# Factor transposes inside the expert stage, staging off GpSimd, v loaded early, and the second output sum on VectorE

### Which function is being tuned?

```python
def ref(x, Wq, bq, Wk, bk, Wv, bv, Wo, bo, Wg, bg, We, be):   # x: (4, 2048, 256), H = 128, 8 experts, top 2
    xn = layernorm(x)
    Q, K, V = xn @ Wq.T + bq, xn @ Wk.T + bk, xn @ Wv.T + bv
    def step(carry, qkv):                       # scan over the 2048 tokens, A0 = I, M0 = 0
        A, M = carry
        q, k, v = qkv
        s_t = sum(k * q)
        u = k / (norm(k) + EPS)
        Au = A @ u
        denom = 1.0 + sum(u * Au)
        A = A - outer(Au, Au) / denom
        M = M + outer(v, s_t * Au / denom)
        return (A, M), M @ q
    attn = scan(step, Q, K, V) @ Wo.T + bo
    gate = softmax(xn @ Wg + bg)
    top2 = the two largest gates of each token, divided by their sum
    ffn = sum over the two experts e of top2[e] * (xn @ We[e].T + be[e])
    return x + attn + ffn
```

### Which lines change?

The 33 transposes of the factors are issued in three parts after the expert pairs 23, 24 and 25 of each pass, all into pYa, and VectorE evicts them and stages the first two YT. In the loop of panels ScalarE stages YT and VectorE makes LT, both of which GpSimd did; in the output stage ScalarE stages YT, in the same buffers as before it. v is loaded straight into the free half of GR during the expert pairs 10 to 25 of the second pass, one chunk a pair, and is no longer loaded in the output stage. GpSimd adds only the first ys to x; VectorE adds the second ys to the projection as it evicts it, which frees pOut, and then adds GpSimd's sum. The diff, cut to its core:

```diff
@@ -116,6 +116,9 @@
     ROW = D + 2
     SLOTS = 8
     BIG = 8388608.0
+    Y_PARTS = ((0, 10), (10, 21), (21, 32))
+    Y_AFTER = 23
+    V_AFTER = SLOTS + 2
 
     x_v = x.rearrange("b (k p) d -> k p b d", p=P)
     out_v = out.rearrange("b (k p) d -> k p b d", p=P)
...
@@ -625,13 +628,13 @@
                     j = 2 * (n % PAIRS) + t
                     at = sp.value_load(table[j:j + 1, r:r + 1], min_val=0, max_val=E * CAP + (SPARE - 1) * P)
                     sp.dma_start(xs[slot][:, t], rows[r][bass.ds(at, P), :]).then_inc(xs_loaded[slot], 16)
-
-
-            sp.wait_ge(v_stored[0], 16 * K // 2)
-            sp.wait_ge(v_stored[1], 16 * K // 2)
-
-            def load_v(k, par):
-                sp.dma_start(vin[par][:], v_dram[k]).then_inc(v_loaded[par], 16)
+                k = n - PAIRS - V_AFTER
+                if k == 0:
+                    sp.wait_ge(v_stored[0], 16 * K // 2)
+                    sp.wait_ge(v_stored[1], 16 * K // 2)
+                    sp.wait_ge(blocks_gathered, 2 * NJ)
+                if 0 <= k < K:
+                    sp.dma_start(GR[:, grp(k), 0:P], v_dram[k]).then_inc(v_loaded, 16)
 
             def load_x_again(k, par):
                 sp.dma_start(xin[par][:], x_v[k]).then_inc(in_loaded[par], 16)
...
@@ -645,18 +648,14 @@
                 sp.dma_start(out_v[k], obuf[par][:]).then_inc(out_stored[par], 16)
 
             for k in range(2):
-                load_v(k, k)
                 load_x_again(k, k)
             for s in range(SLOTS):
                 sp.wait_ge(ys_sent[s], RANKS * PAIRS // SLOTS * 32)
-            sp.wait_ge(y_full, 3 * NJ)
+            sp.wait_ge(y_full, len(Y_PARTS) * NJ)
             load_ys(0, 0)
             load_ys(1, 1)
             for k in range(K):
                 par = k % 2
-                if k + 2 < K:
-                    sp.wait_ge(vs_ready, k + 1)
-                    load_v(k + 2, par)
                 store_out(k, par)
                 if k + 2 < K:
                     load_ys(k + 2, par)
...
@@ -877,68 +872,15 @@
             for j in range(NJ):
                 if j:
                     pool.wait_ge(panel_full, j * K)
-                    pool.wait_ge(update_full, j * K)
-                last = j == NJ - 1
-                for par in range(0 if last else 2):
-
+                for par in range(2):
                     gp.tensor_copy(YT[par][:], ident[:].unsqueeze(1).broadcast_to([P, B, P])).then_inc(yt_blank, 1)
-                    st.done(gp.memset(LT[par][:], 0.0))
+                    if j == 0:
+                        gp.memset(LT[par][:], 0.0).then_inc(lt_blank, 1)
                 for n in range(j * PAIRS, (j + 1) * PAIRS):
                     send_back(n)
 
-                if last:
-                    break
-                st.wait()
-                for s in range(SLOTS):
-                    pool.wait_ge(ys_sent[s], ((j + 1) * PAIRS + SLOTS - 1 - s) // SLOTS * 32)
-                pool.wait_ge(yt_ready, 2 * j * K + 4)
-                pool.wait_ge(y_rd_kept, 2 * (j + 1))
-
-                def stage_yt(g, par):
-                    for h in range(2):
-                        rows = block_rows(j, h)
-                        gp.tensor_copy(YT[par][rows, :, rows], YTs[rows, grp(g), :]).then_inc(yt_ready, 1)
-                        pool.wait_ge(yt_ready, g * 2 + (2 * j * K + h + 1))
-
-                def make_lt(g, par):
-                    pool.wait_ge(panel_kept, g + (j * K + 1))
-                    for h in range(2):
-                        rows = block_rows(j, h)
-                        cols = block_rows(j + 1, h)
-                        gp.tensor_tensor(LT[par][rows, :, cols], GR[rows, grp(g), cols],
-                                                RDall[rows, grp(g)].unsqueeze(2).broadcast_to([BLK, B, BLK]),
-                                                ALU.mult).then_inc(lt_ready, 1)
-                        pool.wait_ge(lt_ready, g * 2 + (2 * j * K + h + 1))
-
-                def step(g, par):
-                    pool.wait_ge(panel_full, g + (j * K + 1))
-                    stage_yt(g + 2, par)
-                    if not (isinstance(g, int) and g < 2):
-                        pool.wait_ge(update_full, g + (j * K - 1))
-                    make_lt(g, par)
-
-                step(0, 0)
-                step(1, 1)
-                with pool.Fori(1, K // 2 - 1) as i:
-                    for par in range(2):
-                        step(i * 2 + par, par)
-                for g in (K - 2, K - 1):
-                    pool.wait_ge(update_full, g + j * K - 1)
-                    make_lt(g, g % 2)
-
-
-            for s in range(SLOTS):
-                pool.wait_ge(ys_sent[s], RANKS * PAIRS // SLOTS * 32)
-            pool.wait_ge(yt_ready, 2 * (NJ - 1) * K + 4)
-
-            def stage_yt4(g, par, done):
-                pool.wait_ge(w_full, done)
-                for h in range(2):
-                    rows = block_rows(NJ - 1, h)
-                    gp.tensor_copy(YT4[par][rows, :, rows], YTs4[rows, grp(g), :]).then_inc(yt_ready, 1)
-
-                    pool.wait_ge(yt_ready, g * 2 + (2 * (NJ - 1) * K + h + 1))
-
+
+            pool.wait_ge(ys_full, RANKS * PAIRS)
             st.done(gp.memset(upper[:], 1.0))
             st.done(gp.memset(gst[:], 0.0))
             st.wait()
...
@@ -952,8 +894,6 @@
 
             def add_in(k, par, i):
                 pool.wait_ge(in_loaded[par], i * 48 + 48)
-                st.done(gp.tensor_tensor(yin[0][par][:], yin[0][par][:], yin[1][par][:], ALU.add))
-                st.wait()
                 gp.tensor_tensor(xin[par][:], xin[par][:], yin[0][par][:], ALU.add).then_inc(in_summed, 1)
 
             pool.wait_ge(gates_split, 1)
...
@@ -1104,42 +1043,31 @@
                     if n + 1 < (j + 1) * PAIRS:
                         keep_xs(n + 1)
                     weigh(n)
-                last = j == NJ - 1
-                if last:
-
-                    act.wait_ge(ys_full, RANKS * PAIRS)
-                    for par in range(2):
-                        copy(YT4[par][:], ident[:].unsqueeze(1).broadcast_to([P, B, P])).then_inc(yt4_set, 1)
-                yts = YTs4 if last else YTs
-
-                act.wait_ge(y_full, 3 * j + 2)
-                for h in range(2):
-                    rows = slice(HALF * h + BLK * j, HALF * h + BLK * (j + 1))
-                    ins = copy(yts[rows, :, 0:BLK // 2].rearrange("c p i -> c i p"),
-                               pYb[0:BLK, :, h * HALF:(h + 1) * HALF])
-                ins.then_inc(y_kept, 1)
-
-                act.wait_ge(y_kept, j + 1)
-                act.wait_ge(y_rd_kept, 2 * (j + 1))
-                if last:
-                    act.wait_ge(yt4_set, 2)
-                else:
-                    act.wait_ge(yt_blank, 2 * (j + 1))
-                for g in range(2):
-                    for h in range(2):
-                        rows = slice(HALF * h + BLK * j, HALF * h + BLK * (j + 1))
-                        copy((YT4 if last else YT)[g][rows, :, rows], yts[rows, grp(g), :]).then_inc(yt_ready, 1)
-
-                if last:
+                if j == NJ - 1:
                     break
+                act.wait_ge(yt_ready, 2 * j * K + 4)
 
                 def keep_panel(g):
                     act.wait_ge(panel_full, g + (j * K + 1))
                     copy(GR[:, grp(g), BLK * (j + 1):2 * P], pP[:, :, BLK * (j + 1):2 * P]).then_inc(panel_kept, 1)
 
-                with act.Fori(0, K) as g:
-                    keep_panel(g)
-
+                def stage_yt(g, par):
+                    for h in range(2):
+                        copy(YT[par][y_rows(j, h), :, y_rows(j, h)], YTs[y_rows(j, h), grp(g), :]).then_inc(yt_ready, 1)
+
+                with act.Fori(0, K // 2 - 1) as i:
+                    for par in range(2):
+                        keep_panel(i * 2 + par)
+                        stage_yt(i * 2 + par + 2, par)
+                keep_panel(K - 2)
+                keep_panel(K - 1)
+
+            act.wait_ge(yt_ready, 2 * (NJ - 1) * K + 4)
+
+            def stage_yt4(k, par):
+                for h in range(2):
+                    rows64 = y_rows(NJ - 1, h)
+                    copy(YT[par][rows64, :, rows64], YTs[rows64, grp(k), :]).then_inc(yt_ready, 1)
 
             def keep_w(k, par, done):
                 act.wait_ge(w_full, k + 1)
...
@@ -1178,13 +1108,17 @@
                 keep_m(k)
                 if within(k + 2, K):
                     keep_w(k + 2, par, k + 1)
+                if within(k + 4, K):
+                    stage_yt4(k + 4, par)
                 keep_gt(k + 1)
 
             step(0, 0)
             step(1, 1)
-            with act.Fori(1, K // 2 - 1) as i:
+            with act.Fori(1, K // 2 - 2) as i:
                 for par in range(2):
                     step(i * 2 + par, par)
+            step(K - 4, 0)
+            step(K - 3, 1)
             step(K - 2, 0)
             keep_ot(K - 1)
 
...
@@ -1524,42 +1456,64 @@
```

(134 more changed lines are left out.)

### What did one profiled run look like?

The page is one execution under the profiler, slowest core; times in us unless marked ns, Lnnn a source line. Parts: engine busy times, 40 slices in busy tenths (PEclk is TensorE's granted clock), DMA queues, the critical chain, the costliest instruction groups (busy, mean ns, idle before and its releaser), DMA issues. The chain is left out here.

```text
span 799.3 us, 16619 instructions
## 1 busy us (share of the span) xinstructions
PE 714.6 (89%) x5389; PEld 603.1 (75%) x5389; DVE 496.8 (62%) x1150; ACT 409.6 (51%) x920; POOL 476.8 (60%) x547
## 2 busy tenths in 40 slices
PE   6889889969999998999998896998998986999994
PEld 3666656658997997898876675987775766999994
DVE  4887777698649469866799402332997003566663
ACT  4777768657579539950254544220454544333331
POOL 3004777497788888101377775440577774687785
PEclk9999999989999999999699999997899998999999
DMA  9502653302222540000466675000266674899996
GB/s 287 204 27 86 180 179 127 105 22 104 90 88 81 163 110 2 2 2 14 115 190 185 200 205 153 1 0 1 94 180 181 212 235 145 256 289 320 320 310 199
DMA packets 90750, 113.24 MB, mean 142 GB/s; under 512 B 8908, under 2 KB 79160, under 8 KB 90424
## 3 DMA queue, kind: packets, MB, share of 16 engines
q1 hardware_dynamic: 76856, 74.43, 31.8%
q0 software_dynamic: 13824, 37.91, 13.2%
HBM read 59.71 MB, written 52.59 MB: 140 GB/s over the span
## 5 line engine op out<-in xcount | busy, mean ns | idle before, releaser
L873 POOL DMA_INDIRECT ys<-xs x144 | 149.6, 1039 | 77.7 <-ACT xs L977 43.6
L1802 PE MATMUL pYb<-we_sb,xsT 128*128 x576 | 149.6, 400 | 6.0 <-issue 3.9
L728 POOL DMA_INDIRECT rows<-ring,place x128 | 126.5, 988 | 45.4 <-issue 43.8
L1802 PEld LDWEIGHTS pYb<-we_sb,xsT 128*128 128x128 f32 x576 | 102.0, 194 | 35.4 <-issue 25.1
L977 ACT ACTIVATE xs<-pYb,xs 128x256 f32<-128x256 f32 x144 | 60.4, 471 | 89.0 <-PE pYb L1802 89.0
L1624 PE MATMUL qb<-wq,qx 128*128 128x392 f32 x256 | 92.0, 509 | 5.8 <-DVE qkv L1234 5.8
L1436 DVE SCALAR_TENSOR_TENSOR Vr<-bank,twoI 128x512 f16<-128x512 f32 x123 | 74.8, 681 | 12.5 <-PE bank L1722 12.4
L1624 PEld LDWEIGHTS qb<-wq,qx 128*128 128x128 f32 x256 | 48.6, 198 | 40.6 <-issue 9.9
L977 ACT ACTIVATE xsT<-pYb 128x512 f32<-128x512 f32 x72 | 43.0, 597 | 56.1 <-PE pYb L1790 56.0
L977 ACT ACTIVATE Xr<-bank 128x512 f16<-128x512 f32 x100 | 56.8, 612 | 14.1 <-PE bank L1735 11.9
L1735 PE MATMUL bank<-Vr,Xr 128*128 128x128 f16 x492 | 50.2, 223 | 6.9 <-DVE Vr L1436 6.9
(11 more groups left out here) (248 smaller groups left out, 1643.5 us busy)
## 6 DMA issues: line engine op xcount, KB each, us to landing
xs<-rows SPq DMA_DIRECT2D x144, 129.0 KB, 2.4
yin<-ys SPq DMA_DIRECT2D x32, 512.0 KB, 5.6
ring<-in_x SPq DMA_DIRECT2D x16, 512.0 KB, 8.7
xin<-in_x SPq DMA_DIRECT2D x16, 512.0 KB, 6.5
out<-obuf SPq DMA_DIRECT2D x16, 512.0 KB, 3.4
v_dram<-qkv SPq DMA_DIRECT2D x16, 256.0 KB, 2.6
vin<-v_dram SPq DMA_DIRECT2D x16, 256.0 KB, 6.4
ys<-xs POOLq DMA_INDIRECT x144
```

Of the source, the lines that this page charges most:

```text
L728: gp.indirect_dma_start(rows[r], bass.IndirectOffsetOnAxis(ap=place[:, q, r, t:t + 1], axis=0), ring[q % 3][:, t, columns(r)], None).then_ ...
L873: gp.indirect_dma_start(ys[r], bass.IndirectOffsetOnAxis(ap=xs[slot][:, t, id_of(r)].bitcast(I32), axis=0), xs[slot][:, t, x_of(r)], None) ...
L1802: ins = mm(pYs[n % 2][:, t], xsT[n % 2][:, t, c], we_sb[:, c, bass.ds(at, D)], start=(c == 0), stop=(c == DC - 1))
```

### What were the times without the change?

| | before |
|---|---|
| median of 3 runs | 803.81 us |
| profiled execution | 801.08 us |
| its span | 799.3 us |
| PE busy | 714.6 us (89%) |
| DVE busy | 496.8 us (62%) |
| POOL busy | 476.8 us (60%) |
| ACT busy | 409.6 us (51%) |

### Did it help?

Faster: a run takes 2.9% less time than it did.

The changed kernel takes 779.68 us, the median of four runs from 779.5 to 781.03 us, beside 804.04 us (802.05 to 804.4) for the kernel before: ratio 0.9706, 95% interval 0.9686 to 0.9725. That is faster by about 24 us, and 785 us was forecast. The kernel before, run again beside the later kernels, had medians of 802.51 us (798.82 to 805.57) and 803.46 us (802.59 to 806.44), so a difference of 1 or 2 us between kernels is not clear of the noise.

What follows compares the result with a forecast made beforehand. TensorE was taken to bound the loop and, without v, the output stage, but to stand nearly still between expert products and panels. Sum: 803.8 - 6.5 - 6 - 8 + 2 = 785 us, range 775 to 795.

Steps and rivals of the forecast that it cites:

- TensorE stands between the expert pass and the panels, and hidden transposes give 6.5 us: First boundary: transposes and evictions moved inside the expert stage fill about 8.3 us before the first panel; 6.5 us won.
- Second boundary: 6 us won, 2 us of them lost again to the v loads: After the second expert pass: hidden transposes win 6 us; v's 4.2 MB moved into that expert stage lose 2 us.
- the forecast of near 310 GB/s: Second expert stage: one v block per pair brings DMA from 206 GB/s near 310 GB/s; 2 us lost.
- The loads of ys hold the first output chunk: Second boundary: loads of ys still wait for the last scatter and hold the first output chunk; 6 us won there.
- Output stage: without v's traffic TensorE is the limit; 0.6 us a chunk, 8 us: Output stage: without v DMA needs about 6.6 us a chunk, TensorE 6.8; 0.6 us for each of 13 chunks, 8 us.
- VectorE's new add of about 1.2 us stays in its slack: Output stage: VectorE's add of about 1.2 us replaces a GpSimd add of 2.37 us; may stall, mostly in VectorE's slack.
- The loop of panels and updates stays: Loop of panels and updates: bound by TensorE, so its time stays as before.
- the stalls beside GpSimd: Output stage: VectorE's new add reads SBUF alone and may stall, like v's scaling, 2.21 us beside a GpSimd add.

### Why was the prediction right, and where its steps were not?

The time was forecast at 785 us with a range of 775 to 795, and the kernel took 779.7 us against 804.0. The main cause of the gain is that the stretches where TensorE stood or was held had two limits of nearly equal size, and the change removed both; the runs show this for the first boundary (from the first expert pass to the loop of panels, 7.7 us won) and for the output stage (its 15 chunks took 104.4 us instead of 113.3, 8.9 won). Between the two the lead of the span grew from 7.7 to 13.7 us, and 1.2 us were lost at the end. For the second boundary the traces show how much was won, but only in part by what.

- **TensorE stands between the expert pass and the panels, and hidden transposes give 6.5 us.** The first boundary gave 7.7 us, so the size was near. The step that named the cause missed half of it: it credited the place of the transposes alone and put the staging off GpSimd at nothing. With the loop's YT and LT left on GpSimd the kernel took 786.6 us, and the first boundary kept only 1 to 2 us of its gain, because GpSimd still scattered until 491.2 us and its first LT came at 493.86 us, with the transposes long done. That the forecast of this term came out is in part luck: the other half of the change was there unpriced. The reverse is not shown as cleanly. With the transposes put back behind the last pair and the staging off GpSimd the kernel took 808.5 us, more than the kernel before, but there the new form of the transposes takes 14.1 us where the old one took 8.3. In the trace of the kernel before GpSimd's first staging copy waited 4.62 us for the first panel, so taking it off GpSimd alone would not have brought that panel forward.
- **Second boundary: 6 us won, 2 us of them lost again to the v loads.** The terms were 8.8 won and 2.8 lost. The lead fell by 2.8 us between the last gather of diagonal blocks and the last scatter to ys of the second pass, of which the v loads explain about 2.4: with v put back into the output stage the last scatter came that much earlier. From the last scatter to the first output sum it grew by 8.8. Part of the 8.8 is the output's second sum and not the transposes: with both adds back on GpSimd the first sum came 13.6 us after the last scatter instead of 10.8, which is 2.8 us. What the staging of YT did there was not run. DMA stood at 0.85 and 264 GB/s with v, so the forecast of near 310 GB/s was too high: the v loads of successive pairs were issued 3.1 us apart in the mean (570.92 to 617.98 us for 15 steps), and a pair's 0.52 MB with 0.26 MB of v every 3.1 us is 250 GB/s.
- **The loads of ys hold the first output chunk.** In the changed kernel they hardly did. The first ys landed for GpSimd's add at 664.79 us and the sum started at 667.61, just after both the add (667.18) and the projection. TensorE arrived at the same time, so the two waits coincided.
- **Output stage: without v's traffic TensorE is the limit; 0.6 us a chunk, 8 us.** It gave 8.9 us, 0.59 us in each of 15 chunks where 13 were counted. From 684 to 764 us TensorE was busy 79.45 of 80 us, against 76.03 before; DMA, at 0.99 in two of the windows, is close behind it. The step that missed is the cause: the gain was put on the DMA need, and GpSimd's add was treated as a companion. The runs showed two limits of 7.2 to 7.5 us a chunk: v's transfer, and the ring of load, GpSimd's adds, sum and store, which took 14.5 us for two chunks with two adds and 13.4 us with one. With both adds back on GpSimd the stage took 112.4 us, with v back in it 112.6, with both 113.6, against 104.4 as changed; the kernel times were 786.2, 784.1, 786.4 and 779.7 us. Moving the sum alone in the kernel before did not change its time (801.7 against 802.5 us). So the sum on VectorE shortens the stage by 1 to 2 us while v is loaded in it and by 8.0 us once it is not. Of what v costs there, the part of the full DMA and the part of the slowed scaling of v (below) were not told apart.
- **VectorE's new add of about 1.2 us stays in its slack.** It took 1.225 us in the median of 16 and 2.65 us at most, when it met a GpSimd add. TensorE waited for VectorE ahead of a projection only once in the stage, for 2.4 us. What the sum left out is the end: nothing follows there to hide the second add, and the time from the last sum's start to the end of the span grew from 4.65 to 5.85 us, 1.2 us.
- **The loop of panels and updates stays.** It did: from the first panel's first matmul to the last panel's last one it was 50.6 us before (491.5 to 542.1) and 50.0 us after (484.5 to 534.5).

On the stalls beside GpSimd: the scaling of v took 2.21 us beside a GpSimd add before, 0.68 us in the changed kernel, where it comes before the add, and again 2.10 us when v was loaded in the output stage. The Trainium skill, SBUF — State Buffer, section "Who interferes with whom", states that a VectorE instruction with two SBUF inputs contends with a GpSimd instruction that reads SBUF, and that the one issued second blocks. The traces agree: with v in the output stage the GpSimd add ran from 731.61 to 733.98 us and the scaling, begun at 732.44, ended at 734.54, 0.56 us behind it.

On the restart: in the kernel before TensorE had stood 4.53 us ahead of the first panel, its eight matmuls took 3.08 us, and the granted clock over them was 0.55, near the lower of its two levels. With the new transposes behind the last pair it had stood 3.25 us, and they took 3.15 us at a granted clock of 0.56. In the changed kernel it had not stood, and they took 1.68 us at 1.00. The Trainium skill, TensorE: Matmul & The Clock Gate, section "What's actually happening", has a clock of 1.2 GHz for an idle engine and 2.4 GHz for a busy one. The trace agrees: 1.68 to 3.15 us is that factor within 7%.

### What carries over to other kernels?

Before you move work away from a wait, ask what would be there next: here GpSimd's scatters stood behind the transposes, and v's transfer behind the ring of buffers. The transposes moved by themselves were worth 1 to 2 us at the first boundary, where they and the staging together gave 7.7; in the output stage either part by itself took 1 to 2 us off, and both 8.9. An ablation of one part in the new kernel (take it out and measure) then overstates it, and trying the part alone in the old kernel understates it; do both, and undo both together. A ring of load, add and store with two buffers should be summed leg by leg and held against what the busiest engine needs for two chunks, and an add moved out of it still costs its full time in the last chunk.

### What did the runs show of the hardware that was not expected?

- The order in which two loads landed went with a stall on another engine. With v loaded in the output stage and one add on GpSimd, the v block landed right after the x block that released GpSimd's add, and the scaling of v (0.68 us alone) took 2.08 us in the median of 16 chunks, while the GpSimd adds kept their 2.4 us. With v loaded earlier it took 0.68 us in the median, even with both adds on GpSimd, where three of the 16 met an add and took 1.44 to 1.83 us.
- With the loop's staging on GpSimd the kernel lets its copies begin only when the scatters have landed: the last was issued at 490.24 us, took 0.96 us of GpSimd, and the first copy began at 493.15, 1.94 us later, which is the wait for the landing.
- Evicting 11 transposed blocks of 32 columns took VectorE 1.36 us a half, 2.7 us for both, against 1.4 us for TensorE to make them. Here the eviction, not the transpose, sets the length of this step.
